# Placing the four down products of the last block's feed-forward before or inside the causal attention

## What was changed

All four pairs dm and dn stand between stage 2 and the attention, each half followed by two steps of the first pass (mx, or the mr and mt of a finished set). The first sx step stands behind tile 2 and the second behind tile 3. The two places inside the attention are gone, and with them the cost entries by which first-pass steps were spread around them.

```diff
--- before.py
+++ after.py
@@ -58,7 +58,6 @@
 LAG = 3
 RING = ("mx", "mt", "ct", "fa", "fb")
 CT_LATER = 2
-DOWN_AFTER = {2: 2, 13: 3}
 HALF1 = 3
 EARLY = 4
 AHEAD = 3
@@ -188,7 +187,7 @@
     if kind == "mx":
         _, j, _, i, c, _ = step
         return 64 + (BLK if c < j else (i + 1) * P)
-    return {"mr": 192, "ct": 640, "fa": 400, "fb": 400, "dn": 400}.get(kind, 0)
+    return {"mr": 192, "ct": 640, "fa": 400, "fb": 400}.get(kind, 0)
 
 
 def products_time(step):
@@ -198,7 +197,7 @@
         _, j, _, kt = step
         columns = BLK - max(0, kt - TPB * j) * P
         return columns + 128 if kind != "pv" else columns + columns // 2 + 64
-    return {"ct": 256, "fa": 384, "fb": 1024, "dm": 1792, "dn": 1792}.get(kind, 0)
+    return {"ct": 256, "fa": 384, "fb": 1024}.get(kind, 0)
 
 
 def stage3_plan():
@@ -236,8 +235,6 @@
                 _, j, p, last_kt = both[1]
                 ready = [x for t, x in extras if t <= batch][:2]
                 main += ready
-                if batch in DOWN_AFTER:
-                    main += [("dm", NB - 1, DOWN_AFTER[batch]), ("dn", NB - 1, DOWN_AFTER[batch])]
                 del extras[:len(ready)]
                 if last_kt == TPB * (j + 1) - 1:
                     main.append(("cx", j, p))
@@ -273,8 +270,6 @@
     plan, done, turns = [], 0, []
     for k, s in enumerate(main):
         goal = max(done, min(goals[k], limit[k])) if k < len(limit) else len(maxima)
-        if s[0] == "dn":
-            goal = min(goal, done + 2)
         for u in maxima[done:goal]:
             (turns if u[0] == "mt" and k > first[0] else plan).append(u)
         done = goal
@@ -308,8 +303,8 @@
         plan.append(s)
         if s[:2] in (("fg", b), ("f1", b)):
             plan += take(2)
-    for i in range(2):
-        plan += [("dm", b, i)] + take(2) + [("dn", b, i)] + take(2) + first[i:i + 1]
+    for i in range(TPB):
+        plan += [("dm", b, i)] + take(2) + [("dn", b, i)] + take(2) + first[max(0, i - 2):max(0, i - 1)]
     return stage1_plan() + plan + [s for s in plan3 if s not in plan]
```

## The program it belongs to

```python
xn = _layernorm(x)
x = x + L1_attn(xn) + L1_ffn(xn)

def L1_attn(x):                      # 16 heads of 16, S = 2048
    q = heads(x @ W_q.T)
    c_kv = x @ W_dkv.T               # 64 wide
    k, v = heads(c_kv @ W_uk.T), heads(c_kv @ W_uv.T)
    scores = where(causal, -inf, q @ k.T)
    ctx = softmax(scores / 4) @ v
    return ctx @ W_o_w.T + W_o_b

def L1_ffn(x):                       # 704 wide inside, padded to 768
    g = (x @ gate_w.T) * gate_s
    u = (x @ up_w.T) * up_s
    return ((silu(g) * u) @ down_w.T) * down_s
```

## Baseline

| | |
|---|---|
| time, median of 3 runs | 953.98 us (953.58 to 954.11) |
| time of the profiled execution | 954.48 us |
| its span | 952.8 us |
| mean granted TensorE clock | 0.964 |
| TensorE matmul busy | 850.6 us, 89% |
| VectorE busy | 670.6 us, 70% |
| ScalarE busy | 420.9 us, 44% |
| GpSimd busy | 236.4 us, 25% |
| first to last addition of a down product tile (line 1247) | 463.3 to 522.5 us |

### Its profile

The page is one execution under the profiler, slowest core; times in us unless marked ns, Lnnn a source line. Parts: engine busy times, 40 slices in busy tenths (PEclk is TensorE's granted clock), DMA queues, the critical chain, the costliest instruction groups (busy, mean ns, idle before and its releaser), DMA issues. The chain is left out here.

```text
span 952.8 us, 17035 instructions
## 1 busy us (share of the span) xinstructions
PE 850.6 (89%) x5944; PEld 551.9 (58%) x5944; DVE 670.6 (70%) x1576; ACT 420.9 (44%) x624; POOL 236.4 (25%) x280
## 2 busy tenths in 40 slices
PE   4688989889848898989799999999999999999997
PEld 3478778788746787776544444444444444444445
DVE  5653755737667766657577888888888888898723
ACT  3231332314123222323245654566755666666683
POOL 2751643626234423332110110001000111100011
PEclk9899989999878999999889999999999999999999
DMA  9000000000045211154322431413202321331001
GB/s 309 11 0 1 0 1 1 1 1 1 1 159 201 93 66 68 66 139 137 100 58 68 98 76 31 106 45 78 57 23 62 95 69 49 75 78 49 20 3 45
DMA packets 30338, 60.63 MB, mean 64 GB/s; under 512 B 3568, under 2 KB 12528, under 8 KB 29232
## 3 DMA queue, kind: packets, MB, share of 16 engines
q1 hardware_dynamic: 30256, 59.54, 22.2%
HBM read 40.65 MB, written 18.74 MB: 62 GB/s over the span
## 5 line engine op out<-in xcount | busy, mean ns | idle before, releaser
L1260 DVE TENSOR_REDUCE mxp<-bank 128x1 f32<-128x512 f32 x384 | 248.0, 686 | 38.1 <-PE bank L813 34.3
L1002 ACT ACTIVATE pr<-pairA 128x1024 f32<-128x1024 f32 (+1 forms) x160 | 150.2, 939 | 162.1 <-PE pairA L833 148.8
L853 PE MATMUL bank<-pr,vv 128*32 128x256 f32 (+1 forms) x2304 | 194.4, 382 | 0.9 <-ACT cxT L1012 0.9
L1405 POOL TENSOR_SCALAR_AFFINE_SELECT pr<-pr 128x256 f32<-128x256 f32 x128 | 50.5, 406 | 427.0 <-ACT pr L1002 427.0
L1265 DVE CUSTOM_DVE_ANT_0 junk<-bank,cmask 128x128 bf16<-128x128 f32 (+3 forms) x256 | 118.9, 487 | 40.1 <-PE bank L813 38.7
L1002 ACT ACTIVATE pr<-pairB 128x1024 f32<-128x1024 f32 (+2 forms) x160 | 135.9, 849 | 6.5 <-PE pairB L833 6.5
L813 PE MATMUL bank<-ks,qs_early 63*128 63x512 f32 (+3 forms) x264 | 91.5, 437 | 5.6 <-DVE mxp L1260 3.0
L853 PEld LDWEIGHTS bank<-pr,vv 128*32 128x32 f32 x2304 | 52.0, 109 | 72.3 <-issue 49.2
L813 PEld LDWEIGHTS bank<-ks,qs_early 63*128 63x128 f32 x264 | 41.6, 187 | 57.8 <-issue 55.7
L813 PE MATMUL bank<-ks_late,qs_late 63*128 63x512 f32 (+2 forms) x200 | 71.2, 421 | 3.4 <-DVE mxp L1260 2.0
L1362 POOL TENSOR_TENSOR hT<-hr,hT 128x512 fp32r<-128x512 f32 x36 | 46.3, 1288 | 97.4 <-ACT hT L920 97.4
(11 more groups left out here) (164 smaller groups left out, 1383.0 us busy)
## 6 DMA issues: line engine op xcount, KB each, us to landing
scr_q<-qks SPq DMA_DIRECT2D x24, 256.0 KB
scr_k<-qks SPq DMA_DIRECT2D x24, 256.0 KB
qs_early<-scr_q SPq DMA_DIRECT2D x44, 126.0 KB
ks_late<-scr_k SPq DMA_DIRECT2D x10, 512.0 KB
ks<-scr_k SPq DMA_DIRECT2D x8, 384.0 KB
ks_late<-scr_k SPq DMA_DIRECT2D x8, 384.0 KB
ks<-scr_k SPq DMA_DIRECT2D x6, 512.0 KB
qs_late<-scr_q SPq DMA_DIRECT2D x20, 126.0 KB
```

Source lines behind the costliest of these rows:

```text
L853: mm = pe.matmul(bank[0][32 * c:32 * c + 32, lo - hf * 2 * P:2 * P], vv[:, kt, 2 * p + e, :], pr[:, g % 4, e, lo:(hf + 1) * 2 * P], start= ...
L1002: act.activation(pr[:, g % 4, :, off:], gu[g % 2][:, :, off:], ACT.Exp, scale=QK_SCALE)\
L1260: dve.tensor_reduce(to, scores[:], AX_X, ALU.max).then_inc(S["mx_red"], 1)
L1405: pool.affine_select(out=square, in_=square, compare_op=ALU.is_ge, fill=0.0, base=0, pattern=[[0, 2], [1, P]], channel_multiplier=-1).then ...
```

## A guess before measuring

TensorE was taken as the limit at the seam and in the attention, except at the wait for the row. Gains 2.9 + 2.0 + 1.5 + 1.5 = 7.9 us, less about 2, gave about 6: 948.0 us, range 944.0 to 952.6.

## Measured

The kernel now needs 0.83% less time.

| | before | after |
|---|---|---|
| time, median of 5 runs each | 953.58 us (953.47 to 954.11) | 946.86 us (945.13 to 947.93) |
| ratio, 95% interval | | 0.9917 [0.9897, 0.9937] |
| profiled execution, its span | 954.48, 952.8 us | 947.93, 946.2 us |
| mean granted TensorE clock | 0.964 | 0.971 |
| TensorE matmul busy | 850.6 us | 843.0 us |

The kernel is 6.7 us faster. From the page of the kernel after: the busy times, and of the 40 slices TensorE's busy tenths and its granted clock in tenths.

What follows compares the result with a forecast made beforehand.

Steps and rivals of the forecast that it cites:

- The wait is hidden: Before the first scores: TensorE's wait for the DMA of negated maxima goes, 2.9 us; the scores start near 473.
- The clock stays up: From the first scores on: TensorE's clock stays at 2.4 GHz instead of 1.2, giving 2.0, 1.5 and 1.5 us.
- twice 1.0 us for the half products: Down product in the low stretch: nine matmuls of half a product take 2.29 us against 1.31, twice 1.0 us.
- 1.5 and 1.5 for the matmuls behind them: Behind the halves: 7.01 us busy at 0.71 lose 2.0, 0.5 counted already; 19.15 busy at 0.92 lose 1.5.
- What does not come back: First attention steps: eight fewer maxima to fill waits for exponentials; about 2 us of the sum is lost again.
- its 7.9: Seam and start of the attention: summed gain of wait and clock, 2.9 + 2.0 + 1.5 + 1.5 = 7.9 us.
- The moved products are neutral: The two products moved out of the attention: 1.34 us per half there, the same as in front.
- The way to the other side: Start of the attention: TensorE waits for ScalarE, the clock falls there, 6 us and two more return, 956; slower 0.07.

## Afterwards

### Why the prediction was right

**The wait is hidden.** In the kernel before, TensorE stood for 2.87 us until a DMA brought the row of negated maxima that the first scores of the attention read. The prediction was that the first scores, behind the third down product instead of the first, start near 473 and find the row landed. They start at 473.24, and the wait is gone. The stretch from the first down product to the fifth finished head pair, in which both kernels do the same work, fell from 81.69 to 75.52 us. The wait is the right cause: with only the row's DMA issued ahead of six stores on its queue, and no compute engine's order changed, the wait was gone too, and the stretch was 73.64 us. In the kernel before the row had stood ready on the chip since 456.52; its DMAs were issued from 461.75 to 464.38, behind the stores, and it was there at 467.28. The Trainium skill, in "DMA: Bandwidth & Descriptors", section "Queues, rings and completion order", says that each DMA engine takes the descriptors of one ring in order. The trace agrees: the DMA engines moved 191 GB/s from 464.39 to 466.20, and the row came only when that traffic had ended (0.03 busy from 466.50 to 467.28). How much of the delay was the late issue and how much the data ahead of the row, no run separates.

**The clock stays up.** The prediction counted 5.0 us for it: twice 1.0 us for the half products, 1.5 and 1.5 for the matmuls behind them. TensorE's busy time in the stretch fell by 5.02 us, at a granted clock of 1.00 instead of 0.92 (2.4 GHz throughout, against 1.2 GHz in parts). With 20 throwaway matmuls in the wait, in the kernel before, the scores still waited for the row, yet the clock stayed at 1.00 and the stretch fell by 4.83 us. So the low clock came from standing still, and it cost more than the wait itself. By the Trainium skill, "TensorE: Matmul & The Clock Gate", section "What's actually happening", activity releases the throttle and a block that watches how busy TensorE is sets it. The run with the throwaway matmuls agrees. One reading of the prediction was too simple: it had the clock low from 467.28 on. It fell at 466.2, inside the wait, was full again from 473.0 to 476.5, and was low a second time to 483.3, after waits of only 0.61 and 0.36 us. With the row early the same two waits stood there and the clock stayed at 1.00; why the second spell follows the first is not shown.

**The main cause of the outcome**, 6.7 us less time, is therefore the wait for the row together with the clock that fell in it. Both together cost 8.05 us in the traced executions. It is not that the products left the attention. With only the first two score steps moved behind the second product, and the other two products left in the attention, the kernel took 946.59 us, ratio 0.9936 [0.9913, 0.9960], as fast as the changed kernel with 946.86. With all four products ahead but the scores behind the first, wait and low clock came back, and it took 952.94 us, ratio 0.9992 [0.9972, 1.0012].

**What does not come back.** The prediction took about 2 us off its 7.9, because eight steps of the first pass (score products with a maximum on VectorE) no longer stand between the first attention steps and their exponentials. No row gave that size. The stretch gained 6.17 of 8.05 us, so 1.88 stayed out, 1.70 of it time in which TensorE was not busy; that the guess came so near is luck. With the eight steps kept behind the first scores the stretch was 73.56 us, 1.96 less than with the change. The mechanism was right for 1.35 us of this, the time not busy. The other 0.61 us is busy time that the prediction did not have; at most 0.53 of it comes from products whose halves nothing parts (2.41 us against 1.33 and 1.34). The missing steps do not open the waits by themselves either. With the same eight steps and all four products ahead, but the row early and the first two scores behind the first and second product, the time not busy was 4.52 us against 5.69 with the change. So by these traces the new waits need both: few steps left to fill, and first scores that come only behind products three and four.

**The moved products are neutral.** The prediction said so from 1.34 us per half in both places. All four halves of the two moved tiles did take 1.33 or 1.34 us. With four products ahead and the row early, the stretch from the first scores on was 70.10 us against 69.85 with the row early alone, so neutral holds to a quarter of a microsecond.

**The total** was 946.86 us against 948.0 forecast. The seam gave 6.17 us, the forecast 6. The rest of the difference between the two profiles was not in the sum, and no run ties it to the change. The tail was 1.27 us shorter because a drop of the clock there is missing; of the eight traced kernels five have the drop and a tail of 11.2 to 11.8 us, three lack it and have 10.3 to 10.4, one of them a kernel that gained nothing at the seam, and one of the five has all four products ahead. The seam began 0.80 us later; over the eight traces it began between 457.66 and 461.13. The way to the other side, a clock that falls at the start of the attention instead, did not come: the clock was 1.00 from 464 to 500.

### What to carry to other kernels

Look at the granted clock behind every wait of TensorE of some microseconds: a wait of 2.87 us cost 8.05 here, more than half of it as low clock. Then ask why the awaited DMA is late before moving compute: a small row was issued behind six stores of 256 KB each on one queue, and in the traced executions issuing it first took 8.05 us from the stretch where hiding it behind two products took 6.17. Time the cheaper remedy too: the kernel with the early row took 955 us or more in seven of ten executions, so its gain stands in the trace and not in the time, while the changed kernel took 945.13 to 947.93 us in all five. When work is moved to fill a hole, see what filler it takes along: eight steps taken from between the first scores opened 1.35 us of new waits.

### What the runs showed of the hardware

- The low clock did not last longer when more matmuls followed the wait: with four products ahead and the scores behind the first, it was low from 466.4 to 480.0, where before it was low from 466.2 to 473.0 and from 476.5 to 483.3; the busy time of the stretch was 74.77 and 74.85 us.
- The clock can fall while TensorE still stands: in the wait of 2.87 us it was 1.00 up to 466.2 and 0.50 from there, 1.1 us before the next matmul.
- The same wait does not always bring a lower clock: each kernel stands 1.73 us ahead of the first down product; in seven traces the clock stayed at 1.00 and nine matmuls took 1.30 or 1.31 us, in one it was 0.50 from 458.7 to 462.1 and they took 2.21.
- Eighteen matmuls of 256 columns without a break took 2.41 us, two groups of nine with first-pass steps between them 1.33 and 1.34; single matmuls start 0.12 us apart in both at full clock, and 0.21 us apart at half.
